# Second attention: offsets per query tile of 128, masks on the diagonal 128 columns, inserted matmuls in pairs of steps

### What is the reference?

```python
    def taylor_exp(x):      # f(x) = [1, x / d^(1/4), vec(x x^T) / (sqrt(2) sqrt(d))]
        ...
    qf = taylor_exp(q)
    kf = taylor_exp(k)
    A = jnp.einsum('bhnf,bhmf->bhnm', qf, kf)
    A = jnp.tril(A)
    y = jnp.einsum('bhnm,bhme->bhne', A, v)
    z = 1.0 / (jnp.einsum('bhlf,bhlf->bhl', qf, jnp.cumsum(kf, axis=2)) + EPS)
    y = y * z[..., None]
    out = y.transpose(0, 2, 1, 3).reshape(b, l, N_HEADS * V_DIM) @ Wo
```

### What does the change do?

PRE becomes a table per query tile of 128 columns: 16 offsets for each pair of heads and each head, where there were three per pair. The mask covers the 128 columns of the diagonal tile alone, and `take_out1` adds, for every query tile, the sum of the values of all key tiles before it. The column sums are taken per 128 tokens, in eight instructions where there were three; the 64 matmuls that form the table have 16 columns where there were 3, and stand behind the steps of the first round of the attention; a counter on GpSimd fills the rows for the denominators. In rounds with more than eight steps the inserted matmuls come at even steps alone, and in all rounds they begin one step earlier. The masks and the normalization change places in VectorE's order.

```diff
@@ qkv1_pe: the 64 matmuls at its end go
-            e.wait_ge(j_xs, 1)
-            e.wait_ge(d_ev, NFC * NT)
-            for p in range(8):
-                for c in range(NFC):
-                    w0 = c * 512 + (p % 4) * 128
-                    m = e.matmul(G[1][:, p * 3:p * 3 + 3], WV1[p // 4][:, w0:w0 + 128],
-                                 XSB[:, c * 3:c * 3 + 3], start=(c == 0), stop=(c == NFC - 1))
-            m.then_inc(j_pre, 1)
@@ qkv1_dve
-                elif g in (11, 25, 35):
-                    i = (11, 25, 35).index(g)
-                    e.reduce_sum(xsv[:, :, i], XL[i].rearrange("p (c t) -> p c t", c=NFC), axis=AX.X)
+                elif g in (9, 11, 25, 27, 31, 33, 37, 39):
+                    i, h = divmod((9, 11, 25, 27, 31, 33, 37, 39).index(g), 2)
+                    e.reduce_sum(xsv[:, 4 * h:4 * h + 4, i, :],
+                                 XL[i][:, 2048 * h:2048 * h + 2048].rearrange(
+                                     "p (c t k) -> p c t k", c=4, t=4), axis=AX.X)
...
@@ pieces_by
-            return -(-total * max(0, k - 2) // max(1, n - 3))
+            at = k - k % 2 if n > 8 else k
+            return min(total, -(-total * max(0, at - 1) // max(1, n - 3)))
@@ att1_pe, values
+                if kt == 0 and b == 1:
+                    e.wait_ge(j_prc, 1)
@@ att1_pe, fill
+                if b == 0:
+                    e.wait_ge(j_xs, 1)
+                    e.wait_ge(d_ev, NFC * NT)
+                    for p in range(8):
+                        for c in range(NFC):
+                            w0 = c * 512 + (p % 4) * 128
+                            m = e.matmul(pool[:, p * 16:p * 16 + 16], WV1[p // 4][:, w0:w0 + 128],
+                                         XSB[:, c * 16:c * 16 + 16], start=(c == 0), stop=(c == NFC - 1))
+                    m.then_inc(j_pre, 1)
@@ take_out1
-            if qc == 0:
-                e.tensor_copy(TU1[b % 3][:, :], G[b % 2][:, :]).then_inc(u_po, 1)
-            else:
-                e.tensor_scalar_add(TU1[b % 3][:, 0:512], G[b % 2][:, 0:512],
-                                    PRE[0][:, 3 * p + qc - 1:3 * p + qc])
-                e.tensor_scalar_add(TU1[b % 3][:, 512:1024], G[b % 2][:, 512:1024],
-                                    PRE[1][:, 3 * p + qc - 1:3 * p + qc]).then_inc(u_po, 1)
+            e.tensor_tensor(TU1[b % 3].rearrange("p (a t k) -> p a t k", a=2, t=4),
+                            G[b % 2].rearrange("p (a t k) -> p a t k", a=2, t=4),
+                            PREV[:, p, :, 4 * qc:4 * qc + 4].unsqueeze(3).broadcast_to([128, 2, 4, 128]),
+                            AL.add).then_inc(u_po, 1)
@@ att1_dve
-                w = 512 - 128 * j
                 e.wait_ge(u_sq, i + 1)
-                pv = P1[i % 4].rearrange("p (a f) -> p a f", a=2)[:, :, 128 * j:512]
-                e.scalar_tensor_tensor(pv, pv, 1.0,
-                                       MASK[:, 0:w].unsqueeze(1).broadcast_to([128, 2, w]),
+                pv = P1[i % 4].rearrange("p (a f) -> p a f", a=2)[:, :, 128 * j:128 * j + 128]
+                e.scalar_tensor_tensor(pv, pv, 1.0, MASK[:, 0:128].unsqueeze(1).broadcast_to([128, 2, 128]),
                                        AL.add, AL.mult).then_inc(u_msk, 1)
...
+            for j in range(4):
+                mask(0, j)
+            e.wait_ge(j_cnt, 1)
+            e.wait_ge(j_pre, 1)
+            e.tensor_copy(PREV[0:64, :, 0, :], G[1][0:64, 0:128].rearrange("p (r t) -> p r t", t=16))
+            e.tensor_copy(PREV[64:128, :, 1, :], G[1][64:128, 0:128].rearrange("p (r t) -> p r t", t=16))
+            e.drain().then_inc(j_prc, 1)
...
```

More of the change, by code:

```diff
@@ L131, in build_program @@
     d_out = sem("d_out")
-    ONES_F = sbuf("ONES_F", [128, 128], F32)
     ONES_M = sbuf("ONES_M", [128, 128], BF16)
@@ L154, in build_program @@
     THRV = sbuf("THRV", [128, 2], F32)
[L155 to L158, removed]
+    PRE = sbuf("PRE", [128, 256], F32)
+    ONES_F = PRE[:, 0:128]
     X = sbuf("X", [128, NFC * T], F32)
@@ L218, in build_program @@
     DT1 = DT
+    XS = at("XS", 128, F32, R_WP)
+    XSB = at("XSB", 128, BF16, R_WP + 512)
+    XS3 = at("XS3", 32, F32, R_WP + 768)
+    QM = at("QM", 2, F32, R_WP + 896)
     HH = [at(f"HH{i}", 1024, BF16, 2048 * i + (R_Y if i < 16 else R_TU - 32768 if i < 20
@@ L516, in build_program @@
     j_pre = sem("j_pre")
+    j_cnt = sem("j_cnt")
+    j_prc = sem("j_prc")
     d_wo1 = sem("d_wo1")
@@ L1191, in qkv1_dve @@
             e.memset(V1.rearrange("p (n f) -> p n f", f=130)[:, :, 64:66], 1.0)
-            for i in range(3):
-                e.memset(PRE[0].rearrange("p (r q) -> p r q", q=3)[64:128, :, i:i + 1], 512.0 * (i + 1))
-                e.memset(PRE[1].rearrange("p (r q) -> p r q", q=3)[0:64, :, i:i + 1], 512.0 * (i + 1))
             e.wait_ge(c_msk, 1)
@@ L1200, in qkv1_dve @@
             norm = norm_dve(e, 7)
-            xsv = XS.rearrange("p (c q) -> p c q", q=3)
+            xsv = XS.rearrange("p (c q t) -> p c q t", q=4, t=4)
             for g in range(1, 12 * NT, 2):
@@ L1214, in qkv1_dve @@
                     next(norm)
-                elif g in (11, 25, 35):
-                    i = (11, 25, 35).index(g)
-                    e.reduce_sum(xsv[:, :, i], XL[i].rearrange("p (c t) -> p c t", c=NFC), axis=AX.X)
-                elif g == 37:
-                    e.drain()
-                    e.tensor_add(xsv[:, :, 1], xsv[:, :, 1], xsv[:, :, 0])
-                    e.drain()
[L1222 to L1228, removed]
+                elif g in (9, 11, 25, 27, 31, 33, 37, 39):
[3 more added lines that the diff above has]
+                                     "p (c t k) -> p c t k", c=4, t=4), axis=AX.X)
+                elif g == 41:
+                    for t in range(1, 4):
+                        e.drain()
+                        e.tensor_add(xsv[:, :, :, t], xsv[:, :, :, t], xsv[:, :, :, t - 1])
+                    e.drain()
+                    xs3 = XS3.rearrange("p (c q) -> p c q", q=4)
+                    e.tensor_copy(xs3, xsv[:, :, :, 3])
+                    for q in range(1, 3):
+                        e.drain()
+                        e.tensor_add(xs3[:, :, q], xs3[:, :, q], xs3[:, :, q - 1])
+                    e.drain()
+                    xbv = XSB.rearrange("p (c q t) -> p c q t", q=4, t=4)
+                    e.memset(xbv[:, :, 0, 0], 0.0)
+                    e.tensor_copy(xbv[:, :, 1:4, 0], xs3[:, :, 0:3])
+                    e.tensor_copy(xbv[:, :, 0, 1:4], xsv[:, :, 0, 0:3])
+                    for t in range(1, 4):
+                        i = e.tensor_add(xbv[:, :, 1:4, t], xsv[:, :, 1:4, t - 1], xs3[:, :, 0:3])
+                    e.drain().then_inc(j_xs, 1)
         STEP = []
@@ L1237, in build_program @@
         FIRST = [STEP.index((b, 0)) for b in range(NB)] + [len(STEP)]
+        PREV = PRE.rearrange("p (r a t) -> p r a t", r=8, a=2)
         OGRP = [[] if b < 8 or b % 8 < 3 else
@@ L1386, in mask @@
                 i = FIRST[b] + 4 * (b // 8) + j
-                w = 512 - 128 * j
                 e.wait_ge(u_sq, i + 1)
-                pv = P1[i % 4].rearrange("p (a f) -> p a f", a=2)[:, :, 128 * j:512]
-                e.scalar_tensor_tensor(pv, pv, 1.0,
-                                       MASK[:, 0:w].unsqueeze(1).broadcast_to([128, 2, w]),
+                pv = P1[i % 4].rearrange("p (a f) -> p a f", a=2)[:, :, 128 * j:128 * j + 128]
+                e.scalar_tensor_tensor(pv, pv, 1.0, MASK[:, 0:128].unsqueeze(1).broadcast_to([128, 2, 128]),
                                        AL.add, AL.mult).then_inc(u_msk, 1)
+            for j in range(4):
[5 more added lines that the diff above has]
+            e.drain().then_inc(j_prc, 1)
             norm = iter(())
[L1395 to L1398, removed]
+            for b in range(1, NB):
+                qc = b // 8
+                take_out1(e, b - 1)
+                if qc == 0:
                     mask(b, 0)
-                if b >= 3:
-                    normalize1(e, b - 3)
-                if b < 8:
+                    if b >= 3:
+                        normalize1(e, b - 3)
                     mask(b, 1)
-                if b >= 2:
-                    reciprocals1(e, b - 2)
-                if b < 8:
+                    if b >= 2:
+                        reciprocals1(e, b - 2)
                     mask(b, 2)
@@ L1409, in att1_dve @@
                     continue
+                reciprocals1(e, b - 2)
+                normalize1(e, b - 3)
                 if b in (16, 24):
                     norm = norm_dve(e, 8 + (b - 16) // 8)
-                if b >= 16 and b % 8 in (0, 1, 3, 4):
-                    next(norm)
-                    next(norm)
                 n = FIRST[b + 1] - FIRST[b]
                 taken = 0
+                sums = 2 if b >= 16 and b % 8 in (0, 1, 3, 4) else 0
                 for k in range(2, n):
-                    if k > n - 4:
-                        mask(b, k - 1 - (n - 4))
```

(8 more changed lines are left out.)

### Where does the old version spend its time?

The page is one execution under the profiler, slowest core; times in us unless marked ns, Lnnn a source line. Parts: engine busy times, 40 slices in busy tenths (PEclk is TensorE's granted clock), DMA queues, the critical chain, the costliest instruction groups (busy, mean ns, idle before and its releaser), DMA issues.

```text
span 2386.7 us, 29484 instructions; the slowest of 8 cores (2345.5 to 2386.7 us)
## 1 busy us (share of the span) xinstructions
PE 2177.4 (91%) x9812; PEld 815.2 (34%) x9812; DVE 928.9 (39%) x1196; ACT 1120.2 (47%) x1221; POOL 174.4 (7%) x276
## 2 busy tenths in 40 slices
PE   3899899899889789999999995889997999999999
PEld 1322222222222334444444441222122444444443
DVE  3455566665666441111111356655333332111111
ACT  1388787789879233131322124778777131001100
POOL 1111112111112000000000000000000100110000
PEclk8899999899999989999999995989588999999999
DMA  7245346655445755756575102000101654774436
GB/s 97 54 131 144 106 147 147 150 164 157 132 147 176 203 110 155 156 141 141 150 150 106 36 9 55 29 24 20 32 14 32 87 83 78 106 106 71 71 49 102
DMA packets 310639, 242.86 MB, mean 102 GB/s; under 512 B 207456, under 2 KB 272992, under 8 KB 310240
## 3 DMA queue, kind: packets, MB, share of 16 engines
q0 software_dynamic: 111376, 147.87, 30.8%
q1 hardware_dynamic: 199120, 93.12, 15.8%
HBM read 270.83 MB, written 25.69 MB: 124 GB/s over the span
## 4 chain that ended last, share of the span: by engine, by line
PE 75%; DMA 8%; ACT 4%; DVE 4%; issue 3%; DVEq 1%; SPq 0%; POOL 0%; ACTq 0%; POOLq 0%
PE S L1477 13%; PE G L1063 9%; PE G L706 9%; PE S L1051 9%; PE G L1296 6%; PE G L1503 6%; PE S L689 5%; PE G L726 4%; PE S L1276 4%; ACT P L794 2%; PE G L1257 2%; PE S L1153 2%; PE G L735 1%; PE S L1148 1%; ACT PA L1343 1%
## 5 line engine op out<-in xcount | busy, mean ns | idle before, releaser
L794 ACT ACTIVATE P<-S,NEGC 128x1024 bf16<-128x1024 f32 x512 | 550.1, 1134 | 102.5 <-PE S L689 100.7
L1343 ACT ACTIVATE PA<-S,CB 128x1024 bf16<-128x1024 f32 (+1 forms) x320 | 302.7, 988 | 102.7 <-PE S L1276 100.8
L706 PE MATMUL G<-P,V 128*128 128x512 bf16 x1024 | 322.8, 398 | 18.0 <-DVE NRED L872 17.2
L1296 PE MATMUL G<-PA,V 128*128 128x512 bf16 (+3 forms) x640 | 209.5, 416 | 44.9 <-DVE PA L1390 44.5
L689 PE MATMUL S<-QP,KP 64*128 64x512 bf16 x1024 | 206.4, 398 | 27.3 <-ACT P L794 14.4
L1515 ACT ACTIVATE MASK<-S 128x512 bf16<-128x512 f32 x96 | 57.3, 597 | 364.4 <-PE S L1477 364.4
L1051 PE MATMUL S<-XL,W1S 128*128 128x512 bf16 x1024 | 224.2, 381 | 2.9 <-DMA W1S<-w1b 2.9
L1063 PE MATMUL G<-HID,W2S 128*128 128x512 bf16 x1024 | 221.7, 379 | 4.5 <-ACT HID L1075 4.5
L1075 ACT ACTIVATE HID<-S,B 128x512 bf16<-128x512 f32 x128 | 86.9, 687 | 286.3 <-PE S L1051 286.0
L1477 PE MATMUL S<-XL,WGS 128*128 128x512 bf16 x768 | 183.0, 381 | 9.6 <-DMA WUS<-wu 9.6
L1477 PE MATMUL S<-XL,WUS 128*128 128x512 bf16 x768 | 181.4, 379 | 0.0
(11 more groups left out here) (173 smaller groups left out, 1966.7 us busy)
## 6 DMA issues: line engine op xcount, KB each, us to landing
WSL<-w POOLq DMA_DIRECT2D x128, 512.0 KB, 4.9
W1S<-w1b SPq DMA_DIRECT2D x32, 1024.0 KB, 5.7
W2S<-w2b SPq DMA_DIRECT2D x32, 1024.0 KB, 7.8
WGS<-wg POOLq DMA_DIRECT2D x12, 1024.0 KB, 9.1
WUS<-wu POOLq DMA_DIRECT2D x12, 1024.0 KB, 13.4
WDS<-wd POOLq DMA_DIRECT2D x16, 768.0 KB, 8.9
RB<-rden SPq DMA_DIRECT2D x64, 128.0 KB, 3.6
w1b<-WTB POOLq DMA_DIRECT2D x32, 256.0 KB, 3.9
```

The lines of the kernel that those rows point to most:

```text
L706: m = e.matmul(G[b % 2][:, aa * 512:(aa + 1) * 512], V0[:, v0:v0 + 128], P[i % 4][:, aa * 512:(aa + 1) * 512], start=(kt == 0), stop=(kt = ...
L794: e.activation(P[i % 4][:, :], S[:, (i % 2) * 1024:(i % 2) * 1024 + 1024], AF.Exp, bias=NEGC[pr % 2][:, 0:1]).then_inc(s_exp, 1)
L1296: m = e.matmul(G[b % 2][:, aa * 512 + off:(aa + 1) * 512], v1_weights(kt, p, aa), P1[i % 4][:, aa * 512 + off:(aa + 1) * 512], start=(kt = ...
L1343: e.activation(P1[i % 4].rearrange("p (a f) -> p a f", a=2)[:, :, off:512], S[:, (i % 2) * 1024:(i % 2) * 1024 + 1024].rearrange("p (a f) ...
```

### How long did it take before?

| | |
|---|---|
| time, median of three | 2379.01 us |
| profiled execution: its own time / span of the slowest core | 2388.26 / 2386.7 us |
| spans of the eight cores | 2345.5 to 2386.7 us |
| granted TensorE clock of the slowest core, mean | 0.939 |
| busy: TensorE / VectorE / ScalarE | 2177.4 / 928.9 / 1120.2 us |
| masks of the second attention (L1390) | 99.8 us in 128 instructions |
| squares of the second attention (L1343) | 302.7 us in 320 instructions |
| value matmuls (L1296) | 209.5 us in 640 instructions |

### Did it help?

Run time went down by 1.3%.

The changed kernel takes 2351.46 us (median of four runs, 2350.42 to 2355.57) against 2380.45 us for the kernel before: a ratio of 0.9868, 95% interval 0.9849 to 0.9887, or 29 us less. Ratios leave out runs in which one die ran at a lower clock; the slowest core of the profiled execution has a span of 2349.8 us.

The account below looks back on a forecast made before the run. The prediction took the second attention's first block to be held by a loop of VectorE and TensorE, not by either's throughput. Its sum was 2379 - 11 (first block) - 9 (later rounds) = 2359 us, between 2334 and 2386 us.

Parts of the forecast that it names:

- The narrow masks: First block, eight rounds: masks cut to 128 diagonal columns take 0.81 us from the first, about 0.55 from the second; 11 us.
- the loop that the forecast priced: First block: VectorE's take-out, first mask, normalization, second mask, then TensorE's remaining value matmuls; one round lasts 7.68 us.
- The moved matmuls: The 64 small matmuls and their copy move behind the first scores of the second attention; nearly neutral.
- about 9 us of TensorE's waits for masks: Later 24 rounds: of 25 us of TensorE's mask waits, some still in the first block, about 9 us come back.
- ScalarE's squares and TensorE's half clock: Later 24 rounds: these take the rest of the 25 us of mask waits beyond the 9 us expected back.
- The strongest way to slower: Last block: bursts leave sparser TensorE rounds, clock 0.59 instead of 0.78, ending at about 2382 us; slower by over 0.2%: 0.12.

### Why was the prediction right in time and wrong in cause?

The forecast was 2359 us, 20 us faster, by narrower masks: 11 us in the first of four query blocks and 9 us in the other three. Measured were 29 us less (2351.46 us), inside the forecast range, but mostly from another part of the change, so that the forecast came near is luck. The main cause is the order of two VectorE instructions in the last three blocks: each mask now stands ahead of the residual addition of the same step (the one that adds the inserted output projection to the residual X, and so waits for TensorE), where it used to stand behind it. The printed diff leaves these lines out: `if k > n - 4: mask(b, k - 1 - (n - 4))` became `if k >= 4 * qc: mask(b, k - 4 * qc)`. With that order changed alone in the kernel before, the time fell to 0.9880 of it (0.9791 to 0.9969) and the last three blocks from 342.7 to 322.2 us (means of the eight cores, as all block times here); the whole change has 318.2 us. With that order alone put back in the changed kernel the gain was gone (1.0007, 0.9966 to 1.0047; the blocks took 345.8 us). In that second run the new pacing of the inserted matmuls weighs too, since it costs time when the mask stands behind.

- The narrow masks were to give 11 us in the first block: this step failed. The masks became as short as forecast (0.41 us instead of 1.22 and 0.96), but the block took 62.4 us instead of 60.1. With masks of the old width in the changed kernel it took 66.3 us, so the narrow masks gave 3.9 us and the rest of the change cost 6.2. Two things ate the gain. First, the loop that the forecast priced (sums taken out of PSUM, first mask, normalization of an older round, second mask, value matmuls) was followed closely by a second one, which it had not looked at: reciprocal, a store to DRAM, a broadcast back (together 5.0 us), normalization, mask, reciprocal. It held the later rounds at about 7.1 us, where the first loop had held them at 7.7. With the normalization moved behind the masks, so that this loop is broken, those rounds took 5.9 us and the block 53.6 us. Second, the first four rounds became longer, 33.2 us instead of 28.4 (means of the cores). The first of them, which now holds the 64 small matmuls, grew from 6.8 to 8.2 us; the third and fourth together grew from 15.1 to 19.2 us. In the trace the 64 small matmuls now end 7.5 us into the attention, and the load of the projection weights (WO), which must wait for them, is issued just ahead of the first small DMAs of the denominators:

```profile
1436.76 0.55 POOL L1596 DMA_DIRECT2D WO<-wo  x1 [149.95 <-PE G L1316]
...
1438.37 0.24 SPq L1465 DMA_DIRECT2D den<-TV  x1
...
1448.12 0.35 SPq L1469 DMA_DIRECT2D DT<-den  x1
...
1450.79 0.20 DVE L1380 RECIPROCAL DT<-DT 128x8 f32<-128x8 f32 x1 [5.98 <-DMA DT<-den]
...
1451.46 0.58 PE L1303 MATMUL G<-PA,V 128*128 128x256 bf16 x2 [4.00 <-DVE PA L1402]
```

  This timeline of the changed kernel's slowest core shows 9.8 us (1438.37 to 1448.12) from the first store of the denominators to the load that waits for it, which in a later round of the block takes 1.6 us (1470.11 to 1471.75), VectorE standing 5.98 us for a reciprocal, and TensorE 4.00 us for the masks behind it. The kernel before has the same load, issued earlier; here on its core 3:

```profile
1422.57 0.56 POOL L1575 DMA_DIRECT2D WO<-wo  x1 [143.04 <-PE G L1164]
...
1429.51 0.24 SPq L1446 DMA_DIRECT2D den<-TV  x1
...
1436.31 0.35 SPq L1450 DMA_DIRECT2D DT<-den  x1
```

  On the eight cores of that kernel the first store follows the weight load by 7.0 to 7.8 us and the wait for it lasts 4.9 to 8.7 us; in the changed kernel it follows by 1.6 us and the wait lasts 8.0 to 9.8 us. In both, the load that waits is issued 9.6 to 16.1 us behind the weight load, which takes 12.3 to 15.9 us to land. That is between 2.8 us ahead of its landing and 0.2 us behind it, although the stores are issued at two quite different times. That the weight load is what delays the stores fits all cores, but a kernel with the load at another time was not run. The moved matmuls, forecast as nearly neutral, were thus not neutral.
- In the last three blocks about 9 us of TensorE's waits for masks were to come back: the place was right, the size and the reason were not. These waits fell from 20.4 to 3.9 us on one core, about as much on the other seven, and the blocks lost 24.5 us. The forecast took the width of the mask for the length of the wait. With all masks at their old width, but the new order, the waits were 5.6 us and the blocks took 322.0 us, so the width itself gave about 4 us of the 24.5. The full diff has the new order, and the forecast gave it no term.
- ScalarE's squares and TensorE's half clock were to take the rest of those waits: ScalarE took little, since TensorE's waits for the squares only went from 8.4 to 10.0 us on that core. The clock went the other way and added to the gain. The five traced kernels with the mask ahead of the addition spent 44 to 56 us of the last three blocks at half clock (means of the cores), the three with the mask behind it 75 to 119 us. What that is worth shows on two cores of the same execution of the kernel before, and on one after, in the last block (busy us, then the clock):

```profile
1677.00:1818.00 141.00, 127.11 (x586) 35.70 (x584) 63.53 (x91) 123.62 (x130) 1.76 (x2) 0.95 0.11 24
...
1675.00:1831.00 156.00, 143.22 (x572) 35.92 (x582) 63.28 (x90) 125.98 (x129) 1.25 (x2) 0.80 0.10 22
```

```profile
1661.00:1796.00 135.00, 125.29 (x588) 36.30 (x588) 49.67 (x82) 123.16 (x131) 1.15 (x2) 0.97 0.12 25
```

  The first two are cores 3 and 4 of the kernel before: the same work takes 141 us at a clock of 0.95 and 156 us at 0.80. Core 4 of the changed kernel has 0.97 and takes 135 us. So of 21 us on that core about 15 go with the clock. Over all three blocks, core 0 of the kernel before took 336.7 us with 61.8 us at half clock and core 5 took 354.1 us with 109.8, or 0.36 us for each us at half clock. At that rate, an estimate, the 30 us less of half clock in the changed kernel (74.9 to 44.6) are worth some 11 of the 24.5 us. That the clock follows from the shorter waits is an association over eight kernels, not a separate test, and the waits alone do not set it: all eight cores of the kernel before had 19.8 to 20.8 us of them, with 62 to 110 us at half clock. The Trainium skill, "TensorE: Matmul & The Clock Gate", section "What's actually happening", says that the gate sets the rate by how busy the engine has been of late; that kernels with shorter waits spent less time at half clock agrees with it.
- The strongest way to slower was to be the clock, by way of the inserted matmuls that now come in bursts at even steps (2382 us): it did not come about in the changed kernel, where putting the old pacing back left the time at 0.9864 of before (0.9814 to 0.9913). Yet it was not idle: the bursts alone, in the kernel before, made it slower (1.0051, 1.0026 to 1.0076) with 119 us of half clock in the last three blocks instead of 75. With the mask ahead of the addition the pacing no longer showed: 318.2 us with the bursts, 318.1 us without.

### What carries over to other kernels?

On an engine that works in order, look at what stands in front of an instruction that another engine waits for: an addition that itself waits for that engine, placed ahead of a mask, closes a loop between the two. Here moving the mask ahead gave 20.5 us of the last three blocks, and shortening its widest form to a third gave about 4 there. Before pricing a shorter step in a loop, follow the next longest loop through the same engine, with the DMAs in it; the gain ends there (7.1 us a round here, where the first loop had 7.7). When a change has several parts and comes out as forecast, test the parts: here the pacing gave nothing, the width of the masks about 8 us of the means of the cores where 20 were forecast, and the part that gave most of the time had no term in the sum.

### What did the runs show of the hardware?

In the trace VectorE does not pass a waiting instruction: in the kernel before, masks stood behind residual additions that waited 1.60 us and 2.08 us for TensorE, the second with its squares ready since 1542.98 us and started at 1548.05. The Trainium skill, "PSUM — Partial Sum Buffer", section "Engine vs sequencer instructions", says that the queues of ScalarE, VectorE and GpSimd are strictly first in, first out; the trace agrees.

Two cores of one execution that run the same program took 141 us at a granted clock of 0.95 and 156 us at 0.80 for the same block. A change of VectorE's order alone went with a change of TensorE's clock: 75 us of the last three blocks at half clock before, 48 us with the mask moved ahead and nothing else, without a matmul more or less. A store to DRAM and the broadcast back, small as they are, took 5.0 us from the end of the reciprocal to the start of what waited for them. When the first small store followed a weight load by 1.6 us, the load that waits for it was issued 8.0 to 9.8 us after it on the eight cores; in a later round on the slowest core that took 1.6 us.
